# Two additions of GpSimd done by accumulating transfers inside SBUF, with four slots for the attention sum

**Profiler page.** How to read it: one execution, slowest core, us unless ns; L and a number is a source line. 1 busy time by engine, 2 the same in 40 slices (tenths; PEclk the granted TensorE clock), 3 DMA queues, 4 the chain that set the end, 5 groups by cost and what they waited for, 6 DMA issues and landing times.

```text
span 2319.3 us, 44473 instructions
## 1 busy us (share of the span) xinstructions
PE 2255.9 (97%) x11220; PEld 1676.7 (72%) x11220; DVE 2150.0 (93%) x8234; ACT 1731.1 (75%) x3970; POOL 1123.9 (48%) x1166
## 2 busy tenths in 40 slices
PE   4999999999999999999999999999999999999998
PEld 3677777777777777777777777777777777777676
DVE  5789999999999999999999999999999999999986
ACT  3777777777777777777777777777777777777774
POOL 2345445545544544554554454455455445445543
PEclk8999999999999999999999999999999999999999
DMA  2256666665665666666566566666656656666665
GB/s 57 60 120 132 142 133 131 138 138 127 133 143 126 132 142 132 131 138 138 127 133 143 126 132 144 131 131 138 138 127 134 142 127 132 143 132 131 136 124 114
DMA packets 94631, 300.20 MB, mean 129 GB/s; under 512 B 11011, under 2 KB 13315, under 8 KB 78468
## 3 DMA queue, kind: packets, MB, share of 16 engines
q0 software_dynamic: 54432, 231.24, 51.7%
q1 hardware_dynamic: 40164, 68.58, 8.3%
HBM read 35.01 MB, written 33.55 MB: 30 GB/s over the span
## 4 chain that ended last, share of the span: by engine, by line
PE 74%; DVE 23%; issue 1%; ACT 1%; POOL 0%; DVEq 0%; DMA 0%; SPq 0%; POOLq 0%; ACTq 0%
PE bank L412 18%; PE bank L347 13%; PE bank L381 12%; PE bank L348 10%; PE bank L349 10%; DVE bn L680 7%; PE bank L480 5%; DVE weighted L846 4%; DVE t L800 4%; DVE one_hot L814 2%; PE bank L436 2%; PE bank L435 2%; DVE gap L689 1%; DVE one_hot L825 1%; DVE centred L728 1%
## 5 line engine op out<-in xcount | busy, mean ns | idle before, releaser
L890 POOL TENSOR_TENSOR carried<-t,x_tok 128x512 f32<-128x512 f32 x128 | 166.7, 1302 | 1062.7 <-DVE t L800 1062.7
L846 DVE TENSOR_TENSOR weighted<-bank,gates 128x512 f32<-128x512 f32 x896 | 580.0, 687 | 9.4 <-PE bank L349 0.8
L529 ACT ACTIVATE z<-t,shift,rstd 128x128 f32<-128x128 f32 x1024 | 432.5, 483 | 123.8 <-POOL shift L911 123.8
L412 PE MATMUL bank<-squared,wvalue 128*128 128x512 f32 x1024 | 505.2, 596 | 0.3 <-ACT squared L571 0.3
L347 PE MATMUL bank<-exp_hi,z_hi 128*128 128x512 f32 x1024 | 418.1, 408 | 18.4 <-DVE weighted L846 9.1
L349 PE MATMUL bank<-exp_hi,z_lo 128*128 128x512 f32 x1024 | 405.4, 396 | 0.0
L348 PE MATMUL bank<-exp_lo,z_hi 128*128 128x512 f32 x1024 | 404.9, 395 | 0.0
L566 ACT ACTIVATE relu<-bank 128x512 f32<-128x512 f32 x512 | 304.7, 595 | 93.4 <-PE bank L349 93.4
L870 POOL DMA_DIRECT2D weighted<-weighted x378 | 352.6, 933 | 4.9 <-DMA weighted<-weighted 3.0
L571 ACT ACTIVATE squared<-relu 128x512 f32<-128x512 f32 x512 | 308.7, 632 | 0.0
L908 POOL TENSOR_TENSOR rstd<-var_eps,minus_half 128x12 f32<-128x12 f32 (+1 forms) x129 | 290.4, 2251 | 12.7 <-DVE var_eps L710 6.4
(11 more groups left out here) (104 smaller groups left out, 4150.1 us busy)
## 6 DMA issues: line engine op xcount, KB each, us to landing
weighted<-weighted POOLq DMA_DIRECT2D x126, 1024.0 KB, 8.4
weighted<-weighted POOLq DMA_DIRECT2D x126, 512.0 KB, 5.3
x_in<-in_x SPq DMA_DIRECT2D x128, 256.0 KB, 4.8
out<-y_out SPq DMA_DIRECT2D x128, 256.0 KB, 2.0
weighted<-weighted POOLq DMA_DIRECT2D x126, 256.0 KB, 3.3
raw_exp<-in_expert_w SPq DMA_DIRECT2D x1, 512.0 KB
keyrecep<-in_w_key_t SPq DMA_DIRECT2D x1, 256.0 KB, 2.9
wvalue<-in_w_value_t SPq DMA_DIRECT2D x1, 256.0 KB
```

The source lines that it names most:

```text
L412: last = pe.matmul(value[:], wvalue[:, j, :], squared[:, j, :], start=(j == 0), stop=(j == HB - 1))
L529: last = act.activation(dst[:, t, :], src[:, t, :], ACT.Identity, bias=shift[:, row, t:t + 1], scale=rstd[:, row, t:t + 1])
L846: dve.tensor_tensor(weighted[:, q, h * HALF:(h + 1) * HALF, t * C:(t + 1) * C], tiled(expert_ring[c % 4]), gates[:, t, h * HALF:(h + 1) * ...
```

**Starting point.**

| what | value |
|---|---|
| time, median of 3 runs | 2322.73 us (2320.2 to 2322.74) |
| the profiled execution's own time | 2321.15 us |
| its span in the profile | 2319.3 us |
| granted TensorE clock, share of full | 0.995 |
| TensorE (PE) busy | 2255.9 us, 97% |
| VectorE (DVE) busy | 2150.0 us, 93% |
| ScalarE (ACT) busy | 1731.1 us, 75% |
| GpSimd (POOL) busy | 1123.9 us, 48% |
| software queue (POOL's transfers), share of the 16 DMA engines | 51.7% |
| attention sum `carried` on POOL | 1302 ns each, 128 times |
| idle time of POOL before it, waiting for t1 | 1062.7 us |
| folds: 1024, 512 and 256 KB, issue to landing | 8.4, 5.3 and 3.3 us |
| issue of a fold on POOL | 933 ns each |
| one_hot, line 814, mean (steady state, 206 of them) | 301 ns |

**Task.**

```python
def _block(t):                              # t: tokens x 128 channels
    t = _ln(t, ln0_g, ln0_b)
    y1 = _ln(t, ln1_g, ln1_b)
    t = t + (sigmoid(y1) * y1) @ W_out.T    # "attention"
    y2 = _ln(t, ln2_g, ln2_b)
    wht = y2 @ W_whiten.T
    kv = square(relu(wht @ W_key.T)) @ W_value.T
    return t + sigmoid(wht @ W_recep.T) * kv

x = x + _block(_ln_c(x)) + (the same block on the transposed image, transposed back)
# the block works token by token, so both halves are equal: x + 2 * _block
t = tokens(x)
probs = softmax(_ln_t(t) @ router_w + router_b)
top_p, top_i = top_k(probs, 2); top_p /= sum(top_p)
expert_out = _ln_t(t) @ expert_w[e] + expert_b[e]      # 8 experts of 128 x 128
t = t + sum over k of top_p[k] * expert_out[top_i[k]]
x = image(t)
```

**Change tried.** The attention sum's `t1` gets four slots instead of one, and `carried` and `y_sum` are gone. A transfer issued by POOL adds x onto t1 in its slot, and another adds x1 onto the folded experts in `weighted`; VectorE reads x1's carried part from `t1`, and TensorE transposes y from `weighted`. Since a transfer signals 16 where an instruction signals 1, the waits on them count by 16. The attention sum is now issued one step later, after z2 has been made from t1, and in POOL's order ahead of the third fold. Ahead of each pair of transfers POOL runs a one-column addition into a new small tile `paced`. The slots of `weighted` are given free by y's transpose instead of y's sum.

```diff
@@ -163,8 +163,7 @@
         t0 = sb("t0", [P, SLOTS, TILES, C])
         z1 = sb("z1", [P, TILES, C])
         silu = sb("silu", [P, TOKENS])
-        t1 = sb("t1", [P, TILES, C])
-        carried = sb("carried", [P, SLOTS, TILES, C])
+        t1 = sb("t1", [P, UNROLL, TILES, C])
         z2 = sb("z2", [P, TILES, C])
         z2_hi = sb("z2_hi", [P, TOKENS], F32R)
         z2_lo = sb("z2_lo", [P, TOKENS], F32R)
@@ -187,7 +186,7 @@
         one_hot = sb("one_hot", [P, TILES, 2, E])
         gates = sb("gates", [P, TILES, E])
         weighted = sb("weighted", [P, UNROLL, E, TOKENS])
-        y_sum = sb("y_sum", [P, TILES, C])
+        paced = sb("paced", [P, 2, UNROLL])
         y_out = sb("y_out", [P, SLOTS, TOKENS])
 
 
@@ -511,9 +510,10 @@
                             wait_for(pe, y_ready, place - 1)
                             turn_sum(turn_b, g % UNROLL, y_turned)
                         else:
-                            wait_for(pe, y_sum_ready, g)
+                            wait_for(pe, y_sum_ready, g, 16)
                             wait_first(pe, (x_tok_ready, s + 1, 1, 0), (y_ready, place - 1, 1, 0))
-                            turn(turn_b, lambda t: y_sum[:, t, :], y_turned)
+                            slot = g % UNROLL if isinstance(g, int) else (q - 7) % UNROLL
+                            turn(turn_b, lambda t: weighted[:, slot, 0, t * P:(t + 1) * P], y_turned)
 
             pe.wait_ge(ident_loaded, 16)
             pe.wait_ge(x_loaded[0], 16)
@@ -585,7 +585,7 @@
                 if live(g):
                     t, h = divmod(SCALAR_CHUNK, 2)
                     wait_for(act, gates_ready, g)
-                    wait_for(act, y_sum_ready, g - UNROLL)
+                    wait_for(act, y_turned, g - UNROLL)
                     act.wait_ge(experts_done, count(g - 1, CHUNKS, SCALAR_CHUNK + 1))
                     for e in range(HALF):
                         one = slice(e * C, (e + 1) * C)
@@ -610,16 +610,16 @@
                 if live(g):
                     act.wait_ge(shift_t_ready, count(s))
                     wait_for(act, z2_turned, g - 1)
-                    normalise(z2, t1, T1, z2_ready, range(TILES // 2))
+                    normalise(z2, t1[:, (q - 1) % UNROLL], T1, z2_ready, range(TILES // 2))
 
                 g = s + 2
                 if live(g):
                     wait_for(act, x_turned, g)
-                    wait_for(act, carried_ready, g - UNROLL)
+                    wait_for(act, carried_ready, g - UNROLL, 16)
                     act.activation(x_tok[:, (q + 2) % UNROLL], tiled(turn_b), ACT.Copy).then_inc(x_tok_ready, 1)
                 g = s - 1
                 if live(g):
-                    normalise(z2, t1, T1, z2_ready, range(TILES // 2, TILES))
+                    normalise(z2, t1[:, (q - 1) % UNROLL], T1, z2_ready, range(TILES // 2, TILES))
 
             for g in range(2):
                 act.wait_ge(x_turned, count(g))
@@ -777,9 +777,9 @@
 
                 if live(s - 3):
                     wait_for(dve, gated_turned, s - 3)
-                    wait_for(dve, carried_ready, s - 3)
-                    wait_for(dve, y_sum_ready, s - 7)
-                    dve.tensor_tensor(x1[:, (q - 3) % UNROLL], tiled(turn_a), carried[:, 1 - k], ALU.add).then_inc(x1_ready, 1)
+                    wait_for(dve, carried_ready, s - 3, 16)
+                    wait_for(dve, y_sum_ready, s - 7, 16)
+                    dve.tensor_tensor(x1[:, (q - 3) % UNROLL], tiled(turn_a), t1[:, (q - 3) % UNROLL], ALU.add).then_inc(x1_ready, 1)
                 if live(s - 4):
                     dve.wait_ge(top_logit_ready, count(s - 4))
                     dve.tensor_tensor(logit_gap[:], top_logit[:, :, 1], top_logit[:, :, 0], ALU.subtract).then_inc(logit_gap_ready, 1)
@@ -797,13 +797,13 @@
                 if live(s - 1):
                     wait_for(dve, att_done, s - 1)
 
-                    dve.tensor_tensor(t1[:], tiled(att), t0[:, 1 - k], ALU.add).then_inc(t1_ready, 1)
+                    dve.tensor_tensor(t1[:, (q - 1) % UNROLL], tiled(att), t0[:, 1 - k], ALU.add).then_inc(t1_ready, 1)
 
                 if live(s - 3):
                     last_bn = tile_statistics(x1[:, (q - 3) % UNROLL], X1, range(TILES // 2, TILES))
                 if live(s - 1):
                     dve.wait_ge(t1_ready, count(s - 1))
-                    last_bn = tile_statistics(t1, T1)
+                    last_bn = tile_statistics(t1[:, (q - 1) % UNROLL], T1)
                 rows = statistics_rows(s)
                 if rows:
                     last_bn.then_inc(bn_ready, 1)
@@ -841,7 +841,7 @@
                         t, h = divmod(c, 2)
 
                         if c == 0:
-                            wait_for(dve, y_sum_ready, g - UNROLL)
+                            wait_for(dve, y_turned, g - UNROLL)
                         dve.wait_ge(experts_done, count(g - 1, CHUNKS, c + 1))
                         dve.tensor_tensor(weighted[:, q, h * HALF:(h + 1) * HALF, t * C:(t + 1) * C], tiled(expert_ring[c % 4]),
                                           gates[:, t, h * HALF:(h + 1) * HALF].unsqueeze(2).to_broadcast([P, HALF, C]), ALU.mult
@@ -870,24 +870,32 @@
                     pool.dma_start(weighted[:, slot, 0:n].rearrange("p e t -> p (e t)"),
                                    weighted[:, slot, n:2 * n].rearrange("p e t -> p (e t)"), accum_op=ALU.add).then_inc(done, 16)
 
-                if live(s - 5) and not direct(s - 5):
+                def add_tokens(dst, src, done):
+                    pool.dma_start(dst, src, accum_op=ALU.add).then_inc(done, 16)
+
+                sums, joins = live(s - 5) and not direct(s - 5), live(s - 7) and not direct(s - 7)
+                if sums:
                     wait_weighted(pool, s - 5, SCALAR_CHUNK)
                     wait_weighted(pool, s - 5, CHUNKS - 1)
-                if live(s - 7) and not direct(s - 7):
-                    wait_for(pool, y_turned, s - 8)
+                if joins:
                     wait_for(pool, experts_added, s - 7, 16)
+                if sums or joins:
+                    pool.tensor_tensor(paced[:, 0, q:q + 1], minus_half[:, 0, 0:1], minus_half[:, 0, 0:1], ALU.add)
+                if joins:
                     slot = (q - 7) % UNROLL
-                    pool.tensor_tensor(y_sum[:], weighted[:, slot, 0].rearrange("p (t c) -> p t c", t=TILES), x1[:, slot],
-                                       ALU.add).then_inc(y_sum_ready, 1)
-                if live(s - 5) and not direct(s - 5):
+                    add_tokens(weighted[:, slot, 0], x1[:, slot].rearrange("p t c -> p (t c)"), y_sum_ready)
+                if sums:
                     add_halves((q - 5) % UNROLL, 4, halves_added)
 
+                if live(s - 2):
+                    wait_for(pool, z2_ready, s - 2)
                 if not direct(s - 6):
                     wait_for(pool, quarters_added, s - 6, 16)
-                if live(s - 1):
-                    wait_for(pool, t1_ready, s - 1)
-                    wait_for(pool, x1_ready, s - 3)
-                    pool.tensor_tensor(carried[:, 1 - k], t1[:], x_tok[:, (q - 1) % UNROLL], ALU.add).then_inc(carried_ready, 1)
+                if live(s - 2) or live(s - 6):
+                    pool.tensor_tensor(paced[:, 1, q:q + 1], minus_half[:, 0, 0:1], minus_half[:, 0, 0:1], ALU.add)
+                if live(s - 2):
+                    slot = (q - 2) % UNROLL
+                    add_tokens(t1[:, slot].rearrange("p t c -> p (t c)"), x_tok[:, slot].rearrange("p t c -> p (t c)"), carried_ready)
                 if live(s - 6) and not direct(s - 6):
                     add_halves((q - 6) % UNROLL, 1, experts_added)
```

**After the run.** The edit saved 2.7% of the run time.

| | before | after |
|---|---|---|
| time, median | 2321.93 us (2320.2 to 2322.74, 4 runs) | 2256.85 us (2256.05 to 2261.48, 4 runs) |
| ratio after / before | | 0.9725, 95% interval 0.9708 to 0.9742 |
| profiled span, granted clock | 2319.3 us, 0.995 | 2254.2 us, 0.995 |
| VectorE busy | 2150.0 us | 1998.2 us |
| software queue, share of 16 engines | 51.7% | 69.8% |

A forecast was written before the change was run, and what follows sets the result against it. A four-tile step of about 17.7 us was taken as shared by two chains, TensorE almost without a gap, then VectorE. From 2323 us, 30 for one_hot and 18 for the earlier centring came off: 2275 us, between 2248 and 2318.

The forecast's parts named there:

- The direction and the mechanism: POOL's two additions, on neither chain by their own results, slow VectorE; removing both makes the kernel faster, chance 0.78.
- The term for the attention sum: Attention sum beside one_hot, in VectorE's part of the chain: a pair loses 0.23 us, 30 us over 128 steps.
- The term for y's sum: Earlier centring moves z2's low part forward; TensorE's wait for it could give back 25 us, of which 18 counted.
- The centring's loss: Beside y's sum the four centring operations take 2.39 us instead of 4 x 0.342, about 1.0 us lost.
- The rival that y's transfer would arrive too late: Queued behind a 512 KB transfer, landing 2.2 us later than estimated delays VectorE's x1 sum: about 2415 us; slower, chance 0.14.

**Why the prediction was right, and which term was too small.**

**The main cause.** Before the change, POOL's two additions (1.3 and 1.5 us each, once a step) held up VectorE operations that read two SBUF tiles, and both delays lay just in front of something that TensorE waited for. With the additions made by transfers the kernel went from 2321.93 to 2256.85 us, a ratio of 0.9725 (0.9708 to 0.9742). The longest centring operation fell from 1651 to 393 ns and the longest one_hot from 446 to 191, and the chain that ended last went from 74% on TensorE and 23% on VectorE to 96% and 2%.

**The direction and the mechanism: right.** The prediction said that the additions' own results were on no path, and that they cost time by slowing VectorE. A 128x512 addition of spare tiles put back on POOL beside one_hot, its result read by nobody, brought back 44 us (2301.53 against 2257.63 us with a short fill in its place). The same addition on 256 columns, which ended before one_hot began, brought back nothing (2258.6 us). A fill of 1.38 us, longer than the addition but without reads, left one_hot at 181 ns in the median and brought back only 6 to 7 us. So POOL's busy time as such is not the cause, and what holds one_hot up is POOL's reading beside it. Nor did the additions make POOL's reciprocal roots late: before the change POOL waited for VectorE ahead of them in every step (41.1 us in 103 steps). The Trainium skill, page "SBUF — State Buffer", section "Who interferes with whom", says that a VectorE instruction with two SBUF inputs contends with a GpSimd instruction that reads SBUF, and not with one that only writes it. By that rule one_hot collides with the addition and not with the fill, and these runs agree (longest one_hot 509 ns beside the addition, 194 ns beside the longer fill). For y's sum and the centring the cause is taken by likeness: without that addition the longest centring operation fell from 1651 to 393 ns, but only one_hot was tested with an addition of spare tiles.

**The term for the attention sum: right.** It was put at 30 us, from the one_hot pair's 0.23 us in each of 128 steps. With this sum alone made by a transfer the kernel took 2291.76 us against 2324.14, which is 32.4 us. The wait for the first weighted chunk fell from 38.7 to 5.2 us in it, and the chain of the kernel before lost 0.24 us there in the step read, so nearly all of VectorE's delay had been passed on.

**The term for y's sum: the mechanism right, the size little more than half of what it was.** It was put at 18 us. TensorE's weight load waited for z2's low part 20.4 us in 103 steps, which is 25 us over 128 steps, and this was lowered to 18 because ScalarE's high part comes just before. With y's sum alone made by a transfer the kernel took 2290.55 us, 33.6 us less. Two things failed in that step. Taking off 7 us was not needed: the wait went away whole, and no wait for ScalarE's part came in its place. And the 25 us of the row were themselves 8 to 9 us short of the loss. It counts the idle time of the weight load, most of which lies beside the transposes before it; what the chain loses shows in the next pass, which holds it for 0.50 us instead of 0.23, with 0.04 us of issue. That is 0.31 us in the step read but 0.08 us in one step of four, 0.23 us on average: an estimate of 30 us. The last 3 to 4 us were not located.

**The centring's loss was rightly not counted in full.** The prediction put it at 1.0 us a step, four operations of 0.342 us against 2.39 us. The four overlap each other, and without the addition they take 1.13 us, so 1.26 us a step was lost. The changed kernel's VectorE is busy for 152 us less, and 65 us of it came out as time. The rest became waiting: VectorE's wait for the attention product grew from 68.9 to 109.4 us, and it waits 30.1 us for ScalarE's high part of z3, where it did not wait before (400 to 2200 us). TensorE, at 96% of the chain, now sets the pace.

**The rival that y's transfer would arrive too late: it did not, but the margin is small.** The landing was put at 6.9 us after the issue of the 512 KB fold. In the changed kernel y's transfer is issued at 1027.97 us and lands 5.9 us later in the median, near 1033.9, 6.8 us after that fold. VectorE's x1 sum starts at 1017.35 us in the step before, and one step (17.0 us) later is 1034.4: half a microsecond of slack. The only waits of x1 on it were two, of 0.4 us together. The queue carries more (69.8% against 51.7% of the engines; the 1024 KB fold lands after 10.4 us instead of 8.4, the last one after 8.0 instead of 3.3), and none of it reached TensorE.

**What stays open.** The full spare addition cost 44 us where 31 were expected. It started 0.1 us later against t1 than the attention sum had, and made the pair of one_hot longer (0.59 against 0.52 us), which would be 9 of the 13 us; the rest is not accounted for. No kernel put an addition of spare tiles beside the centring, so that it is POOL's reading that held the centring up is not shown by itself. The 6 to 7 us of the longer fill were not traced by a run of their own.

**What to carry to other kernels.**

An addition on POOL is not free because POOL is idle and its result is early: look at what VectorE runs beside it, compare the maximum with the median of those operations, and ask whether TensorE waits behind them. Such work may go to a transfer when the queue has room, or only be placed where VectorE reads a single SBUF tile, as beside the statistics here. And when a short wait of TensorE is priced, take the stretch of the chain with the first matmul after it, over several steps: the row of waits counts the idle time of the weight load, part of which the matmuls before it cover, and the loss shows in the pass behind it.

**What the runs showed of the hardware that was not expected.**

- Where TensorE's weight load had waited 0.28 us for VectorE, the 128x512 pass behind it held the chain for 0.50 us, though the matmuls before had ended only 0.04 us earlier; a pass in an unbroken stream held it for 0.23.
- A POOL fill that reads nothing left the two-input one_hot at 181 ns, but took the TENSOR_SCALAR operation behind it, on only four columns, from 160 to 340 ns in the median, and the time from 2257 to 2264 us. The Trainium skill, page "SBUF — State Buffer", section "Who interferes with whom", names `tensor_scalar` among the operations that can enter a two-port mode, in which they contend with GpSimd for the shared pair of ports. The run agrees, on an operation of only four columns.
- POOL's one-column addition ahead of the transfers takes 463 ns in the median where it starts beside the centring (1027.80 us), and 188 ns at its other place in the step. At the first place the issue of a transfer (1027.07 to 1027.98 us) runs beside it too, so which of the two makes it longer is not shown.
